# Five of the ten sums of the up weights formed during the convolutions, and the stores of the weight stream issued by GpSimd

## What was changed

The sums of the first five units (EARLY) are formed from the up weights that lie in the on-chip memory already, among the four convolutions of the first block; the last five stay in the first block's down products, one in every five half products, with their loads issued between those of the stream. The routed matrix is no longer written out and read back, since its sums are among the first five. The down weights are prepared two units at a time; the last "four" has a buffer of its own place. Squares, norms and the high parts of the operands of a pair move one pair later in the first block's convolutions, and the theta of four pairs is computed at once. All stores to the weight stream are issued from GpSimd's queue, between its masks and low parts.

```diff
-            sp.wait_ge(ring_free, 16)
-            sp.dma_start(w1_dram.ap(), w1_raw.rearrange("p w h k m -> p w (h k m)")).then_inc(w1_out, 16)
...
 
...
+        def sums_for_hops(p):
+
+            return (1, 5, 5, 5, 5)[p]
+
+        def sum_raw(u):
+            return split_raw(u) if u < EARLY else late_raw
+
+        def sum_stage(u):
+            return down_four if u < EARLY else late_four
+
+        def four_stage(d):
+
+            return late_four if d == UNITS - 1 else down_four
+
+        def late_unit(h):
+
+            return EARLY + (h - 6) // 5 if h >= 6 and (h - 6) % 5 == 0 and h <= 26 else None
+
+
+        LATE_LOADS = {17: 5, 20: 6, 22: 7, 24: 8, 27: 9}
...
-            def load_sum(u):
-                if u == 0:
-                    sp.wait_ge(four_stored, 32 * UNITS)
-                else:
-                    sp.wait_ge(sum_lo, u)
-                if is_routed(u):
-                    sp.dma_start(sum_raw.rearrange("p b m -> p (b m)"), w1_dram.ap()[:, u - ROUTED[0], :]).then_inc(sum_in, 32)
-                    return
-                dst = sum_raw.rearrange("p (h q) (k m) -> p h (q k) m", h=2, k=4)
+            def load_late(u):
+                sp.wait_ge(four_stored, 32 * UNITS)
+                sp.wait_ge(sum_lo, u)
+                dst = late_raw.rearrange("p (h q) (k m) -> p h (q k) m", h=2, k=4)
                 for half in range(2):
                     c0 = half * L + up_unit(u) * P
                     sp.dma_start(dst[:, half], up_w.rearrange("(k p) m -> p k m", p=P)[:, :, c0:c0 + P]).then_inc(sum_in, 16)
...
-            for u in range(5):
-                store_split(u)
...
-            for p in range(5):
-                for kind, k in FIRST[p]:
-                    if kind == "split":
-                        store_split(k)
-                    else:
-                        store_down(k)
-                        if k + 2 < UNITS:
-                            load_down(k + 2)
-                        if k == 7:
-                            load_weights(0, 14)
+            for d in range(2, UNITS):
+                load_down(d)
+            load_weights(0, 14)
             load_weights(0, 15)
             load_weights(0, 16)
-            load_sum(0)
...
                 load_weights(0, gi)
-                if gi < 17 + UNITS:
-                    u = gi - 17
-                    store_sum(u)
-                    if u + 1 < UNITS:
-                        load_sum(u + 1)
-            for k, row in enumerate((ln_gamma, ln_beta)):
-                sp.dma_start((gamma, beta)[k], row.rearrange("(o l) -> o l", o=1).to_broadcast([P, L])).then_inc(ln_in, 16)
+                if gi in LATE_LOADS:
+                    u = LATE_LOADS[gi]
+                    load_late(u)
...
+                    if B == 1 and gi == 2:
+                        sp.wait_ge(sum_lo, UNITS)
+                        for k, row in enumerate((ln_gamma, ln_beta)):
+                            src = row.rearrange("(o l) -> o l", o=1).to_broadcast([P, L])
+                            sp.dma_start((gamma, beta)[k], src).then_inc(ln_in, 16)
...
-            mask_x(1)
+            def store_split(u):
+                pool.wait_ge(split_lo, u + 1)
+                at, k = first_row(u), (u + 1) % 5
+                src = split_stage[k].rearrange("p b a m -> p b (a m)")
+                pool.dma_start(wst.ap()[:, at:at + 7:6, :], src[:, 0:2, :]).then_inc(split_stored[k], 16)
+                pool.dma_start(wst.ap()[:, at + 10:at + 11, :], src[:, 3:4, :]).then_inc(split_stored[k], 16)
...
+            def store_three(d):
+                at = 70 + d
+                pool.wait_ge(three_lo, d + 1)
+                src = down_three[d % 2].rearrange("p b a m -> p b (a m)")
+                pool.dma_start(wst.ap()[:, at:at + 1, :], src[:, 0:1, :]).then_inc(three_stored[d % 2], 16)
+                pool.dma_start(wst.ap()[:, at + 30:at + 51:20, :], src[:, 1:3, :]).then_inc(three_stored[d % 2], 16)
+
+            def store_four(d):
+                at = 70 + d
+                pool.wait_ge(four_lo, d + 1)
+                src = four_stage(d).rearrange("p b a m -> p b (a m)")
+                pool.dma_start(wst.ap()[:, at + 20:at + 61:20, :], src[:, 0:3, :]).then_inc(four_stored, 16)
+                pool.dma_start(wst.ap()[:, at + 10:at + 11, :], src[:, 3:4, :]).then_inc(four_stored, 16)
+
+            def store_sum(u):
+                pool.wait_ge(sum_lo, u + 1)
+                at = first_row(u)
+                src = sum_stage(u).rearrange("p b a m -> p b (a m)")
+                pool.dma_start(wst.ap()[:, at + 4:at + 13:8, :], src[:, 0:2, :]).then_inc(sum_stored, 16)
+                pool.dma_start(wst.ap()[:, at + 8:at + 9, :], src[:, 2:3, :]).then_inc(sum_stored, 16)
+                pool.dma_start(wst.ap()[:, at + 2:at + 3, :], src[:, 3:4, :]).then_inc(sum_stored, 16)
...
+            for t in range(1, 4):
+                mask_x(t)
+            store_split(0)
             for t in range(4):
-                if t + 2 < 4:
-                    mask_x(t + 2)
-                op_low_pair(t)
-            for B in range(BLOCKS):
+                if t:
+                    op_low_pair(t - 1)
+                store_sum(t)
+                store_split(t + 1)
+            op_low_pair(3)
+            store_sum(4)
+            for a in range(0, UNITS, 2):
+                store_three(a)
+                store_three(a + 1)
+                store_four(a)
+                for u in ((), (5, 6), (7, 8), (9,), ())[a // 2]:
+                    store_split(u)
+                store_four(a + 1)
+                if a == 4:
+                    mask_x(4)
+            mask_x(5)
+            op_low_pair(4)
+            mask_x(6)
+            store_sum(5)
+            op_low_pair(5)
+            mask_x(7)
+            store_sum(6)
+            store_sum(7)
+            op_low_pair(6)
+            store_sum(8)
+            op_low_pair(7)
+            store_sum(9)
+            for B in range(1, BLOCKS):
...
             def four_high(d):
-                if d:
-                    act.wait_ge(four_stored, 32 * d)
-                act.wait_ge(four_diff, d + 1)
-                act.activation(down_four[:, :, 0, :], down_raw[d % 2], ACT.Copy, scale=down_scale(d)).then_inc(four_hi, 1)
-
-            def sum_high(u):
-                if u == 0:
+                if d == UNITS - 1:
                     act.wait_ge(u0_prod, 2 * UNITS)
                     act.wait_ge(split_stored[0], 64)
+                elif d:
+                    act.wait_ge(four_stored, 32 * d)
                 else:
+                    act.wait_ge(sum_stored, 48 * EARLY)
+                act.wait_ge(four_diff, d + 1)
+                act.activation(four_stage(d)[:, :, 0, :], down_raw[d % 2], ACT.Copy, scale=down_scale(d)).then_inc(four_hi, 1)
+
+            def sum_high(u):
+                if u == EARLY:
+                    act.wait_ge(four_stored, 32 * UNITS)
+                elif u:
                     act.wait_ge(sum_stored, 48 * u)
                 act.wait_ge(sum_diff, u + 1)
-                act.activation(sum_four[:, :, 0, :], sum_raw, ACT.Copy, scale=up_scale(u)).then_inc(sum_hi, 1)
+                act.activation(sum_stage(u)[:, :, 0, :], sum_raw(u), ACT.Copy, scale=up_scale(u)).then_inc(sum_hi, 1)
...
+                    if B == 0 and late_unit(h - 1) is not None:
+                        sum_high(late_unit(h - 1))
+
+            load_x(2)
             split_high(0)
             for t in range(4):
                 u_copy(t, 0)
                 u_copy(t, 1)
                 if t < 3:
                     x_high(t + 1)
-                if t < 2:
-                    load_x(t + 2)
-                square(t)
+                if t:
+                    square(t - 1)
+                sum_high(t)
+                if t == 0:
+                    load_x(3)
+                split_high(t + 1)
+                if t:
+                    op_high(t - 1)
                 if t < 3:
                     next_slab(t + 1)
-                split_high(t + 1)
-                op_high(t)
...
+
+            def take_unit(u):
+                take_bank(u, 0)
+                take_bank(u, 1)
+                if not is_routed(u):
+                    first_squares(u)
+
+            def down_pair(a, splits):
+                three_high(a)
+                if a:
+                    hop_high(0, a // 2 - 1, 1)
+                three_high(a + 1)
+                four_high(a)
+                take_unit(a)
+                for u in splits[:1]:
+                    split_high(u)
+                four_high(a + 1)
+                for u in splits[1:]:
+                    split_high(u)
+                take_unit(a + 1)
+
...
+                down_pair(2 * p, ((), (5, 6), (7, 8), (9,))[p])
+            hop_high(0, 3, 0)
+            three_high(8)
+            hop_high(0, 3, 1)
+            three_high(9)
+            x_high(4)
+            load_x(5)
+            take_unit(8)
+            take_unit(9)
```

(173 more changed lines are left out.)

## The computation

```python
y = irfft(rfft(x * mask) * rfft(K))[..., :L] + (x * mask) * D
y = y * mask
w = top_k(y @ gate_w, 2).sum()
h = relu(y @ up_w) ** 2
shared = h @ down_w                            # up 1024 x 2048, down 2048 x 1024
routed = ((y @ fc1_w) @ expert_w * w) @ fc2_w  # 1024 x 512, 512 x 512, 512 x 1024
out = x + layernorm(shared + routed) * gamma + beta
```

## Where the time went without the edit

| what | value |
|---|---|
| time before, median of 3 runs | 2145.43 us (2142.93 to 2153.06) |
| the profiled execution's own time | 2147.82 us |
| its span | 2146.0 us, 32027 instructions |
| PE busy | 1847.1 us (86%) |
| DVE busy | 1270.7 us (59%) |
| ACT busy | 693.3 us (32%) |
| POOL busy | 273.2 us (13%) |
| bytes moved by DMA | 444.48 MB, mean 207 GB/s |

### One profiled run, no edit

How to read it: one execution, slowest core, us unless ns; L and a number is a source line. 1 busy time by engine, 2 the same in 40 slices (tenths; PEclk the granted TensorE clock), 3 DMA queues, 4 the chain that set the end, 5 groups by cost and what they waited for, 6 DMA issues and landing times. The chain is left out here.

```text
span 2146.0 us, 32027 instructions
## 1 busy us (share of the span) xinstructions
PE 1847.1 (86%) x13512; PEld 1242.5 (58%) x13514; DVE 1270.7 (59%) x2144; ACT 693.3 (32%) x818; POOL 273.2 (13%) x207
## 2 busy tenths in 40 slices
PE   6647972747599999999999999999999999999992
PEld 3425861323287558855784578557855686568640
DVE  7564876544378446844694459545865486547504
ACT  5333554221135213522352225322442234214301
POOL 0021000000002110210021103110221021111201
PEclk9667996878799999999999999999999999999996
DMA  9553657656677646765576567665776476646642
GB/s 263 200 139 113 242 210 254 221 161 206 209 247 241 206 167 238 234 207 200 206 235 210 187 231 249 207 196 188 245 245 187 170 262 226 196 176 227 229 183 68
DMA packets 129457, 444.48 MB, mean 207 GB/s; under 512 B 15714, under 2 KB 48546, under 8 KB 102050
## 3 DMA queue, kind: packets, MB, share of 16 engines
q1 hardware_dynamic: 107650, 394.20, 53.3%
q10 hardware_dynamic: 21664, 48.24, 9.1%
HBM read 386.53 MB, written 55.87 MB: 206 GB/s over the span
## 5 line engine op out<-in xcount | busy, mean ns | idle before, releaser
L1431 PE MATMUL banks<-arena 128*128 128x512 f16 x3360 | 770.7, 387 | 59.7 <-DMA arena<-weight_stream 32.1
L1399 PE MATMUL banks<-arena 128*128 128x256 f16 x5880 | 649.6, 273 | 18.2 <-DVE arena L1613 17.8
L1399 PEld LDWEIGHTS banks<-arena 128*128 128x128 f16 x5880 | 572.6, 98 | 92.6 <-DVE arena L1613 15.2
L1431 PEld LDWEIGHTS banks<-arena 128*128 128x128 f16 x3360 | 326.9, 100 | 438.0 <-issue 55.6
L963 POOL TENSOR_TENSOR arena<-arena 128x256 f32<-128x256 f32 x128 | 137.3, 1103 | 689.1 <-DMA arena<-in_x 689.1
L1726 DVE TENSOR_TENSOR arena<-banks,arena 128x512 f32<-128x512 f32 x80 | 55.2, 691 | 280.8 <-PE banks L1431 280.8
L1302 PE MATMUL wide_bank<-arena 128*128 128x512 f16 (+7 forms) x1344 | 178.1, 290 | 23.8 <-ACT arena L1005 22.4
L1657 DVE TENSOR_TENSOR arena<-arena 128x768 f16<-128x768 f32 (+1 forms) x160 | 185.1, 1198 | 15.1 <-ACT arena L1154 8.3
L1613 DVE TENSOR_TENSOR arena<-banks,arena 128x512 f32<-128x512 f32 x175 | 120.7, 689 | 97.3 <-PE banks L1399 91.1
L1302 PEld LDWEIGHTS wide_bank<-arena 128*128 128x128 f16 x1344 | 119.4, 99 | 94.7 <-ACT arena L1005 23.4
L942 POOL TENSOR_TENSOR arena<-arena 128x512 f16<-128x512 f32 (+1 forms) x34 | 54.7, 1612 | 765.7 <-ACT arena L1045 375.4
(11 more groups left out here) (218 smaller groups left out, 1630.6 us busy)
## 6 DMA issues: line engine op xcount, KB each, us to landing
arena<-weight_stream SPq DMA_DIRECT2D x210, 1280.0 KB, 6.2
arena<-k_padded ACTq DMA_DIRECT2D x62, 512.0 KB, 6.3
arena<-in_x SPq DMA_DIRECT2D x68, 256.0 KB, 4.8
arena<-in_L_ffn_up_w SPq DMA_DIRECT2D x32, 512.0 KB, 7.4
arena<-in_L_ffn_down_w SPq DMA_DIRECT2D x16, 1024.0 KB, 6.7
out<-arena SPq DMA_DIRECT2D x64, 256.0 KB, 3.5
arena<-in_x ACTq DMA_DIRECT2D x60, 256.0 KB, 7.4
weight_stream<-arena SPq DMA_DIRECT2D x30, 512.0 KB, 3.1
```

The lines of the kernel that those rows point to most:

```text
L1399: ins = pe.matmul(o, wt[:, a, k, :], ops[:, A_OP[i], m, k, :], start=(i < 3 and k == j == 0), stop=(k == 3 and j == 2), skip_group_check=True)
L1431: ins = pe.matmul(o, hops[:, u, A_OP[i], a, g * P:g * P + P], wt[:, m, :], start=(i < 3 and u == n == 0), stop=(u == UNITS - 1 and n == 2) ...
```

## Measured

Run time went down by 4.7%.

The changed kernel takes 2045.08 us (median; 2040.07 to 2046.74) against 2144.18 us for the kernel before, on the same chip: a ratio of 0.9528, 95% interval 0.9494 to 0.9561. Its profiled span is 2043.4 us where that of before was 2146.0 us; TensorE is busy for 1829.7 us of it (90%), VectorE for 1226.4, ScalarE for 693.8 and GpSimd for 333.0 us, and 437.12 MB are moved. The table cuts both spans at the same four instructions of TensorE: the first convolution, the first up product, the first down product, and the second block's first up product. The cuts of before are 119.61, 191.35, 348.69 and 585.43 us, those of after 119.17, 181.24, 336.65 and 479.73 us.

A forecast was written before the change was run, and what follows sets the result against it. The prediction took ten serial sums through one buffer to stretch the first block's down phase. Its terms, -85 + 10 - 15 = -90 us from the 2146.0 us span, gave 2055 us, range 2005 to 2110.

The forecast's parts named there:

- two smaller terms: First block, ahead of its down products: 10 us charged for sums among the convolutions, 15 us credited for paired down weights.
- The excess: First block's down products: 236.7 us against about 128 us for a later down phase, some 109 us; 85 won.
- ten steps of 19 us: First block's down phase: ten sums in series through one buffer, some 19 us apart, each after a load wait.
- The convolutions: First block's convolution stage: five added sums take 26 us on VectorE, which was half idle there; 10 us charged.
- The down weights in pairs: Before the first down phase: pairs hide ScalarE's turn and part of the 27.58 us hole; 15 us credited.
- The way to the other side: Down-weight and convolution stages: 90 stores hold GpSimd's queue; at 5 us each, about 2220 us; slower 0.06.

## Looking back

### Why the prediction was right, and where its terms were off

The main cause: in the first block's down products, ten sums of the up weights, one in two and a half half products, each waited for its load and stood in VectorE's and ScalarE's order ahead of the masks, norms and copies that TensorE needed, and its store stood in SyncE's order ahead of loads of the stream. (A half product is 15 matmuls of 128x512, of which a block's down products have 28.) With five sums, one in five half products, and loads asked for ahead, that phase fell from 236.7 to 143.1 us, 93.6 of the 102.6 us between the two profiled spans. TensorE's waits in it fell by 74.8 us (91.1 to 16.3), and its busy time by 18.2 us, at a granted clock of 0.93 instead of 0.78. The prediction had the phase, the time and the main mechanism: 2055 us forecast, 2045.08 measured, range 2005 to 2110. That the sum came within 10 us owes something to luck: its two smaller terms were off by 19.6 and 13.1 us, with opposite signs.

- The excess. The prediction worked out a later down phase as 128 us and so the excess of the first as 109 us, of which 85 would be won. The trace of before shows 123.8 us for the second block's (from 683.12 to 806.88 us), so the excess was 112.9 us, and 93.6 were won. The step was sound: blocks that do the same without sums give the price.
- Why the sums cost. It said that ten steps of 19 us in series fill the phase. That holds, but "five instead of ten" is only part of it: with the five late sums put back to the old cadence, where each load, which must wait for the sum before it, comes too late, the phase took 172.8 us and the kernel 2072.27 us. Taken in this order, some 64 us of the gain lie in fewer sums, the move of the stores and the rest of the change, and about 30 us in spacing and early loads, which were not told apart. It left out that the sums held back the stream too: 32.1 us of TensorE's waits in the phase were for its loads, against 6.1 after.
- The stores' part of this. With ten sums and only the stores moved to GpSimd the phase fell by 18.8 us (time 2131.18 us); with spaced sums and the stores put back on SyncE it was 144.4 us, so the move won it nothing any more. The gains overlap and don't add. The new order of the convolutions, alone in the kernel before, left the phase at 234.3 us.
- The convolutions were the term that was mis-sized, with the wrong sign: 10 us were charged for five more sums, and the stage got 9.6 us shorter. The sums do cost, some 6 us by the difference of two kernels (62.1 against 56.1 us). But the prediction left out what the later squares, norms and operand copies win: alone, in the kernel before, they cut the stage from 71.7 to 56.1 us and the time to 2126.18 us, since ScalarE's copies for the next convolution no longer stand behind an operand copy that waits for the same pair's norm (TensorE's waits for these copies fell from 29.8 to 2.0 us).
- The down weights in pairs were credited with 15 us and gave 1.9. With the stores in SyncE's order the stretch took 137.6 us instead of 157.3, so the move of the stores took 17.8 us back. How much of the 19.7 us the pairs made is not shown, since they were not run alone; the new order of the convolutions alone brought the stretch to 152.9 us.
- The way to the other side was sought in the wrong place. It priced a store on GpSimd at up to 5 us of its time. The issues take 0.54 to 0.90 us each in the trace, 60 us busy time more for GpSimd in all (333.0 against 273.2 us), and off the path: between 100 and 620 us TensorE waited 3.1 us for GpSimd, against 4.2 before. What cost 17 us was an order that the old queue had given for nothing: first the store of a down unit's differences (768 KB of them), then the 1 MB load of the unit after next. On two queues the load went first, the store landed in 7.9 instead of 3.5 us, and ScalarE, with one buffer for what is stored there, waited 46.9 us for it. With all stores on SyncE the kernel took 2028.47 us; with that order swapped there, and no store on GpSimd, 2045.40 us, as much as the changed kernel. The load held back until GpSimd's store had landed gave 2032.75 us, and 145.8 us in the stretch against 137.6; what the last 8.2 us are, the later loads or the queue, stays open.

The Trainium skill, page "DMA: Bandwidth & Descriptors", section "Issuing engines are not separate DMA queues", says that transfers issued by the scalar, sync or gpsimd engine run on the same 16 DMA engines and interleave. The runs here agree: behind the load the 768 KB store landed in 7.8 us from SyncE and 7.9 us from GpSimd; ahead of the load it took 3.5 us from SyncE, and with the load held back 4.1 us from GpSimd.

The same page, section "SWDGE vs HWDGE vs iDMA", says that descriptors of GpSimd's queue are written by software, and that VectorE can lock it out while it runs in a two-port mode. No run here shows such a cost: with the load held back the store landed in 4.1 us from GpSimd, against 3.5 us from SyncE, and whether the 0.6 us between them come from this was not tried.

### What to carry to other kernels

A serial helper that runs beside the main work should be spaced at no less than its own chain of load, compute and store, with the next load asked for ahead; find the phase that is longer than its later repeats and see which engine's program order it holds up. When stores leave the queue on which the loads stand, the order between the two is lost: put a wait where a load would now go ahead of a store that frees a single buffer, or keep that pair on one queue, the store first. A stage that was half idle can take in more work, but look first at what its order of work costs already: here the reorder won more than the added work took.

### What was not expected of the hardware

A 768 KB store issued right behind a 1 MB load (0.28 us in the pair shown) landed in 7.9 us, median of eight, though the two came from different queues; issued ahead of the load (0.9 us in the pair shown, from SyncE) it landed in 3.5 us. With the load held back GpSimd's store took 4.1 us, close to SyncE's 3.5.

Idle time of TensorE also shows in its clock. The mean granted clock was 0.78 in the first down phase of before, with its many waits, and 0.93 in that of after, means between the two levels of 1.2 and 2.4 GHz. In the kernel after, 15 matmuls of one form took 4.76 us right after the 16.36 us hole, at a granted clock of 0.71, and 3.40 us later in the phase, at 1.00; in the hole it was 0.50. By these two rows, an estimate, a wait of that kind cost some 1.4 us more than its own length.
